# Sending the feed-forward scales to all partitions in five column pieces instead of one transfer

## The chip, the cores and the metric

The kernel runs on all 8 NeuronCores of one Trainium2 chip, as one launch. Nothing passes between the cores: cores 2s and 2s+1 both work on sequence s of four, each ends with 256 of its 512 tokens. The metric is the device time of the slowest core in microseconds (us). Engines are called as the profile calls them: PE (matmul), DVE (vector), ACT (scalar), POOL (GpSimd), SP (the queue that issues nearly all DMAs).

## The reference

Two transformer layers on top of a token bias. The part that matters here is the feed-forward of the first layer, whose weights are quantised row by row, and the attention ahead of it, beside which the kernel prepares those weights:

```python
h = h + _L0_attn_ref(_layernorm(h), ...)      # 16 heads, 512 tokens, latent keys and values
h = h + _L0_ffn_ref(_layernorm(h), w_gate_up, w_down)
...
scale = jnp.maximum(jnp.max(jnp.abs(v), axis=axis, keepdims=True) / 127.0, 1e-8)
q = jnp.clip(jnp.round(v / scale), -127.0, 127.0) * scale      # v: a row of w_gate_up (2816 x 512) or w_down (512 x 1408)
```

## The kernel before, in words

The program has five stages: embedding and projections, **attention of the first layer** (the functions that begin with `a_`), its feed-forward (`f_`), the second attention, the second feed-forward. Each engine runs its own list of instructions, written out by hand in program order, and waits on semaphores; a barrier of all engines stands between stages. What follows takes place in the attention stage, in a loop over 16 heads, and at its end.

Beside the heads the feed-forward weights are prepared. Pieces of them go through a ring FW of three buffers (L723 to L760). In heads 0 to 5 DVE takes the largest magnitude of 30 pieces, five in a head. In head 6 it works out one scale for each of 3328 weight rows, and its reciprocal. SP stores both to a small DRAM tensor `scale_scr`: row 0 the scales, row 1 the reciprocals (L815, L816). Since the weights are used transposed, a scale has to stand along the columns, alike in all 128 partitions, so SP loads a row of `scale_scr` back into SW, with every partition reading the same row (L819). From head 7 on POOL multiplies the pieces by SW, three in a head, 27 in all (`weight_mul`, L856), and one head later DVE rounds them (`weight_round`, L861) into W1Q and W2Q, which frees the ring buffer. The first 16 pieces are of w1T: 704 columns each, piece j using columns 704c to 704c+703 of SW with c = j mod 4. The other 11 are of w2T and use the last 512 columns. SW row 0 is loaded once all 27 are done (L823), and DVE uses it in the feed-forward stage (L1595, L1597, L1619).

The order around it:

- **SP** in head h (`a_sync`): WQ of head h (L278, as soon as POOL has split head h-1's), for even h WR (L282), then `weight_sync(h)`: three ring loads of pieces that head h-1 will multiply (L760, each waits until DVE has freed a buffer, so the third waits for the third rounding of head h-1), three loads WVO for sums that ACT takes (L789), and then what h asks for. SP runs a step ahead: its h = 8 stands beside head 7, its h = 9 beside head 8.
- **POOL** in head h (`a_pool`): four normalisations of the probabilities PR (L1031, for token tiles 0 to 3), three multiplications (L856), the split of head h+2's weights WQ into WH and WL (L290, L292), for even h the split of WR (L301, L303).
- **DVE** in head h (`a_dve`): maxima (L1081), reciprocals (L1087), roundings between them, then low halves (L1053, L1010, L1095), and the rotation of the queries (L1062, L1065, L1068, L1074).
- **ACT**: exponentials (L1183), copies, and the sums over WVO (L795), in order, between copies of the turned probabilities (L1172).
- **PE** transposes the normalised tiles (L1285, L1288), so it waits for POOL's normalisations of tiles 0 and 1 once in a head.

Of the kernel before, what the change touches and what calls it, by code (L numbers as in the profile page):

```python
# [18 lines left out]
P = 128  # L19
# [18 lines left out]
ROWS1, ROWS2 = 2 * INTER, D  # L38
# [62 lines left out]
def tower_kernel(nc, a, out):  # L101
    ctx = ExitStack()
    with ctx:
        def sb(name, shape, dt=F32, c=ctx, side="left"):
            return c.enter_context(nc.sbuf_tensor(name, shape, dt, side=side))

        def sem(name, c=ctx):
            return c.enter_context(nc.semaphore(name))
# [610 lines left out]
        CUT, RING = INTER // 2, 3  # L719
# [3 lines left out]
        SW = sb("SW", [P, ROWS1 + ROWS2], F32, arena_f, "right")  # L723
# [4 lines left out]
        scale_scr = nc.dram_tensor("scale_scr", [2, ROWS1 + ROWS2], F32, kind="Internal").ap()  # L728
        fw_in = [sem("fw_in%d" % i) for i in range(RING)]
        fw_used = sem("fw_used"); fw_max = sem("fw_max"); fw_scale = sem("fw_scale"); fw_scr = sem("fw_scr")  # L730
        fw_rows = sem("fw_rows"); fw_mul = sem("fw_mul")
        NATURAL = T1 + 2 * T2
        TURNED = KT * 4 + IT

# [1 line left out]
        PEAKS, SCALE_AT, MULS = 5, 6, 3  # L736
        MULS_AT = NH - TURNED // MULS

        def ring_cols(i):

            if i < NATURAL:
                return D if i < T1 else CUT
            return CUT if i - NATURAL < KT * 4 else D
# [53 lines left out]
        def head_pieces(h):  # L797

            if 1 <= h <= SCALE_AT:
                return range(PEAKS * (h - 1), PEAKS * h)  # L800
            return head_muls(h - 1)

        def weight_sync(eng, h):

            for i in head_pieces(h):
                ring_load(eng, i)
            for i in head_sums(h - 1):
                sum_load(eng, i)
            scr = [scale_scr[r:r + 1, c0:c1].rearrange("o (p t) -> (o p) t", p=P)
                   for r in range(2) for c0, c1 in ((0, ROWS1), (ROWS1, ROWS1 + ROWS2))]  # L810
            if h == SCALE_AT + 1:

                eng.wait_ge(fw_scale, 2)
                for r in range(2):
                    eng.dma_start(scr[2 * r], FSC[:, r, 0:T1]).then_inc(fw_scr, 16)  # L815
                    eng.dma_start(scr[2 * r + 1], FSC[:, r, T1:]).then_inc(fw_scr, 16)  # L816
            if h == SCALE_AT + 2:
                eng.wait_ge(fw_scr, 64)
                eng.dma_start(SW[:, :], scale_scr[1:2].to_broadcast([P, ROWS1 + ROWS2])).then_inc(fw_rows, 16)  # L819
            if h == NH:  # L820

                eng.wait_ge(fw_mul, TURNED)
                eng.dma_start(SW[:, :], scale_scr[0:1].to_broadcast([P, ROWS1 + ROWS2])).then_inc(fw_rows, 16)  # L823

        def weight_peak(eng, i):

# [23 lines left out]
        def weight_mul(eng, i):  # L850

            w = FW[:, i % RING, 0:ring_cols(i)]
            eng.wait_ge(fw_in[i % RING], 16 * (i // RING + 1))
            if i == NATURAL:
                eng.wait_ge(fw_rows, 16)
            eng.tensor_tensor(w, w, piece_rows(i)[0], ALU.mult).then_inc(fw_mul, 1)  # L856

        def weight_round(eng, i):
# [5 lines left out]
        def head_muls(h):  # L864

            if h < MULS_AT:
                return range(0)
            return range(NATURAL + MULS * (h - MULS_AT), NATURAL + MULS * (h + 1 - MULS_AT))
# [716 lines left out]
        def f_dve(eng):  # L1585
# [39 lines left out]
            fx_dve(eng, 1)  # L1625
            attention_residual(eng, 3)
            eng.memset(VB[:, :, :, HD:HD + 1], 1.0).then_inc(ones_ready, 1)
            eng.wait_ge(fw_rows, 32)
            fx_dve(eng, 2)

            def step(n, u, on):
# [834 lines left out]
```

## Time and profile before

| | us |
|---|---|
| median of 3 runs (lowest, highest) | 532.88 (532.42, 533.64) |
| the profiled execution | 531.6 |
| its span, first to last instruction of its slowest core (core 4) | 529.8 |
| spans of the eight cores | 516.2 to 529.8 |

The profiled execution is 1.3 us below the median. All rows, unless a core is named, are those of core 4; times in them are us from the start of the span. The page puts PE at 88% busy, DVE 70%, ACT 48%, POOL 37%. In a timeline row stand start, length, engine, line, operation, output<-inputs and, in brackets, the time for which the engine stood idle before it and what ended that. "x3" is three instructions of one line in a row, their length together.

### The profile page before, as it was taken

To read this page: it belongs to the slowest core of one execution; us is meant where nothing else is said; L and a number is where in the kernel's file an instruction comes from. 1 tells how busy PE (TensorE), PEld (TensorE's weight loads), DVE (VectorE), ACT (ScalarE), POOL (GpSimd) and SP (SyncE) were. 2 spreads that over 40 slices of the span, in tenths; PEclk is the share of its full clock that TensorE was granted. 3 is DMA by queue.
4 is the path that set the end of the run, shared out by engine and by line. 5 is a ranking of instruction groups with operands and counts; after the bars stand their busy time and mean duration, and the time that the engine had idled before them with its cause. 6 is when DMAs were issued, how large, how long until landed. Compare 5 with 4: busy or idle time off the path is not lost.

```text
span 529.8 us, 7908 instructions; the slowest of 8 cores (516.2 to 529.8 us)
## 1 busy us (share of the span) xinstructions
PE 468.8 (88%) x2740; PEld 341.9 (65%) x2740; DVE 369.3 (70%) x787; ACT 256.6 (48%) x582; POOL 194.9 (37%) x252
## 2 busy tenths in 40 slices
PE   3799988679999889799999999789898969999896
PEld 1345455557777677678778888545444448999473
DVE  5995422878888887888788856677576767885353
ACT  3254355244445555554655555323323578885153
POOL 0011124043442435567565664673333402330111
PEclk9989999879999999998888888878789999998999
DMA  7962584244545658366434443483000004551001
GB/s 216 274 183 57 150 244 127 76 110 114 128 110 140 164 149 217 98 172 144 117 109 148 115 136 100 169 241 116 0 0 1 1 1 159 160 163 38 0 1 40
DMA packets 36406, 62.10 MB, mean 117 GB/s; under 512 B 3984, under 2 KB 17296, under 8 KB 36112
## 3 DMA queue, kind: packets, MB, share of 16 engines
q1 hardware_dynamic: 36224, 61.35, 40.5%
q10 hardware_dynamic: 144, 0.26, 0.3%
q8 instruction: 22, 0.36, 0.3%
q14 instruction: 16, 0.13, 0.1%
HBM read 57.90 MB, written 3.70 MB: 116 GB/s over the span
## 4 chain that ended last, share of the span: by engine, by line
PE 49%; DVE 24%; ACT 11%; DMA 6%; issue 3%; POOL 3%; SPq 2%; PEldq 1%; POOLq 0%; ACTq 0%; PEld 0%; DVEq 0%
PE PS L1229 6%; PE PS L1231 5%; PE PS L1230 5%; DVE QPF L1065 4%; DVE QPS L1074 4%; PE PS L2089 4%; PE PS L624 3%; PE PS L650 3%; DVE NMX L1081 3%; DMA wqk_scr<-WQKE 3%; PE PS L1556 3%; ACT PR L1183 2%; PE PS L1755 2%; PE PS L1781 2%; PE PS L1756 2%
## 5 line engine op out<-in xcount | busy, mean ns | idle before, releaser
L1031 POOL TENSOR_SCALAR PR<-PR,RSUM 128x128 f32<-128x128 f32 (+1 forms) x64 | 35.0, 555 | 92.7 <-DVE RSUM L1087 92.5
L1183 ACT ACTIVATE PR<-PS,NMX 128x128 f32<-128x128 f32 (+1 forms) x64 | 33.5, 526 | 55.8 <-DVE NMX L1081 55.6
L856 POOL TENSOR_TENSOR FW<-FW,SW 128x704 f32<-128x704 f32 (+1 forms) x27 | 44.6, 1678 | 5.4 <-DMA SW<-scale_scr 4.8
L1229 PE MATMUL PS<-OPS,QNH 128*128 128x128 f32 (+1 forms) x64 | 26.6, 415 | 13.6 <-ACT PR L1183 9.4
L1172 ACT ACTIVATE PTH<-PS 128x256 fp32r<-128x256 f32 (+2 forms) x48 | 23.5, 490 | 27.5 <-PE PS L1288 27.5
L948 POOL TENSOR_SCALAR GW<-GW,WSC 128x1024 f32<-128x1024 f32 x16 | 18.6, 1164 | 46.6 <-DMA GW<-in_c_fc 28.3
L1095 DVE TENSOR_TENSOR PTL<-PS,PTH 128x256 fp32r<-128x256 f32 (+2 forms) x48 | 26.5, 552 | 8.6 <-ACT PTH L1172 8.1
L2089 PE MATMUL PS<-VB,PT 128*128 128x33 f32 x256 | 30.1, 273 | 0.8 <-DVE RS L1936 0.8
L2089 PEld LDWEIGHTS PS<-VB,PT 128*128 128x128 f32 x256 | 29.8, 192 | 1.3 <-issue 1.2
L1081 DVE TENSOR_REDUCE NMX<-PS 128x1 f32<-128x128 f32 (+1 forms) x64 | 29.3, 478 | 0.6 <-PE PS L1276 0.5
L1229 PE MATMUL PS<-VOH,OTH 128*128 128x512 f32 x64 | 27.1, 424 | 1.6 <-DVE OTL L1103 1.6
L1065 DVE TENSOR_TENSOR QPF<-PS,TRIG 32x256 f32<-32x256 f32 x64 | 26.9, 420 | 2.0
L795 ACT ACTIVATE WVO<-WVO 128x512 f32<-128x512 f32 x32 | 20.0, 626 | 16.4 <-DMA WVO<-in_c_projT 8.3
L609 PE MATMUL PS<-WKV,WQN 128*128 128x128 f32 x96 | 15.3, 299 | 13.9 <-DMA WOT<-in_woT 9.1
L1231 PE MATMUL PS<-VOH,OTL 128*128 128x512 f32 x64 | 26.5, 414 | 0.0
L1288 PE MATMUL PS<-CST,PR 128*128 128x128 f32 x144 | 25.5, 289 | 1.1 <-DVE PTL L1095 0.9
L1230 PE MATMUL PS<-VOL,OTH 128*128 128x512 f32 x64 | 26.4, 412 | 0.0
L1229 PE MATMUL PS<-PTH,OPS 128*128 128x256 f32 (+1 forms) x66 | 22.5, 341 | 3.6 <-DVE PTL L1095 3.6
L1087 DVE RECIPROCAL RSUM<-SUM 128x1 f32<-128x1 f32 x64 | 8.8, 156 | 23.4 <-ACT PR L1183 23.2
L624 PE MATMUL PS<-MSK,TAB 128*32 128x512 bf16 x384 | 23.8, 386 | 0.9 <-DVE MSK L497 0.9
L609 PEld LDWEIGHTS PS<-WKV,WQN 128*128 128x128 f32 x96 | 12.9, 205 | 17.4 <-DMA WOT<-in_woT 9.1
L1229 PE MATMUL PS<-OPS,WH 128*128 128x512 f32 x48 | 22.0, 457 | 2.1 <-DVE OTL L1103 2.1
(252 smaller groups left out, 1416.3 us busy)
## 6 DMA issues: line engine op xcount, KB each, us to landing
FW<-in_w_gate_up SPq DMA_DIRECT2D x22, 256.0 KB, 3.1
FW<-in_w1T SPq DMA_DIRECT2D x16, 352.0 KB, 3.4
WOT<-in_woT SPq DMA_DIRECT2D x16, 256.0 KB, 5.0
WVO<-in_c_fc SPq DMA_DIRECT2D x16, 256.0 KB, 5.3
WVO<-in_c_projT SPq DMA_DIRECT2D x16, 256.0 KB, 4.7
GW<-in_c_fc SPq DMA_DIRECT2D x8, 512.0 KB, 3.9
GW<-in_c_projT SPq DMA_DIRECT2D x8, 512.0 KB, 3.7
SW<-scale_scr SPq DMA_DIRECT2D x2, 1664.0 KB, 9.2
```

Of the source, the lines that this page charges most:

```text
L609: mm = eng.matmul(PS[:, QK_BANK, k * P:(k + 1) * P], WQN[:, u, k * P:(k + 1) * P], WKV[:, u, 0, :], start=True, stop=True)
L624: mm = eng.matmul(PS[32 * r:32 * r + 32, n % 2, :], TAB[:, part, q, :], MSK[:, q, r * S:(r + 1) * S], start=(q == 0 and part == 0), stop=( ...
L856: eng.tensor_tensor(w, w, piece_rows(i)[0], ALU.mult).then_inc(fw_mul, 1)
L1031: eng.tensor_scalar(PR[:, i, 0:(i + 1) * P], PR[:, i, 0:(i + 1) * P], RSUM[:, u, i:i + 1], 1.0, ALU.mult, ALU.mult).then_inc(pn_ready, 1)
L1065: eng.tensor_tensor(QPF[other:other + ROPE // 2, :], rope_psum(j)[r:r + ROPE // 2, :], TRIG[r:r + ROPE // 2, 1, q], ALU.mult).then_inc(qp_ ...
L1081: eng.tensor_reduce(NMX[:, u, i:i + 1], PS[:, bank, col:col + (i + 1) * P], AX, ALU.max, negate=True)\
L1095: eng.tensor_tensor(PTL[:, 0:i + 1, i * P:(i + 1) * P], PS[:, PTB, col:col + (i + 1) * P].rearrange("p (k q) -> p k q", q=P), PTH[:, 0:i + ...
L1183: eng.activation(PR[:, i, 0:(i + 1) * P], PS[:, bank, col:col + (i + 1) * P], ACT.Exp, bias=NMX[:, u, i:i + 1], accum_out=SUM[:, u, i:i + ...
L1229: eng.matmul(out, lhs[0], rhs[0], start=start, stop=False, skip_group_check=skip)
L1230: eng.matmul(out, lhs[0], rhs[1], start=False, stop=False, skip_group_check=skip)
L1231: return eng.matmul(out, lhs[1], rhs[0], start=False, stop=stop, skip_group_check=skip)
L2089: mm = eng.matmul(PS[:, 6 + m % 2, r * (HD + 1):(r + 1) * (HD + 1)], PT1[:, m % 3, r, c * P:(c + 1) * P], VB[:, c, hp, :], start=(c == 0), ...
```

## The change

`fw_rows`, one semaphore, becomes five. A new function `scale_rows` loads given pieces of a row of `scale_scr`: pieces 0 to 3 of 704 columns (352 KB over all partitions), piece 4 of 512 (256 KB). Row 1 is loaded as pieces 0, 1, 2 at the place where the whole was, and as pieces 3, 4 one head later, behind that head's ring loads and sum loads. Row 0 is loaded as 0, 1 in SP's head 14, 2, 3 in head 15, and 4 at the end. Each multiplication waits for its own piece.

```diff
-        fw_rows = sem("fw_rows"); fw_mul = sem("fw_mul")
+        fw_rows = [sem("fw_rows%d" % c) for c in range(5)]; fw_mul = sem("fw_mul")
...
+        def scale_rows(eng, row, *chunks):
+            for c in chunks:
+                q = slice(c * CUT, min((c + 1) * CUT, ROWS1 + ROWS2))
+                eng.dma_start(SW[:, q], scale_scr[row:row + 1, q].to_broadcast([P, q.stop - q.start])).then_inc(fw_rows[c], 16)
...
             if h == SCALE_AT + 2:
                 eng.wait_ge(fw_scr, 64)
-                eng.dma_start(SW[:, :], scale_scr[1:2].to_broadcast([P, ROWS1 + ROWS2])).then_inc(fw_rows, 16)
+                scale_rows(eng, 1, 0, 1, 2)
+            if h == SCALE_AT + 3:
+                scale_rows(eng, 1, 3, 4)
+            if h == NH - 2:
+                eng.wait_ge(fw_mul, KT * 4)
+                scale_rows(eng, 0, 0, 1)
+            if h == NH - 1:
+                scale_rows(eng, 0, 2, 3)
             if h == NH:
                 eng.wait_ge(fw_mul, TURNED)
-                eng.dma_start(SW[:, :], scale_scr[0:1].to_broadcast([P, ROWS1 + ROWS2])).then_inc(fw_rows, 16)
+                scale_rows(eng, 0, 4)
...
-            if i == NATURAL:
-                eng.wait_ge(fw_rows, 16)
+            eng.wait_ge(fw_rows[(i - NATURAL) % 4 if i < NATURAL + KT * 4 else 4], 16)
...
-            eng.wait_ge(fw_rows, 32)
+            for c in range(5):
+                eng.wait_ge(fw_rows[c], 32)
```

SP's list from its h = 8 to the start of its h = 10 (the loads named WQ, WR, FW, WVO are those above), as the difference of the two kernels:

```order
 L278 DMA WQ<-wqk_scr 128x384 [waits wl_ready]
 L282 DMA WR<-in_wpe 128x3x128 [waits rl_ready]
 L760 DMA FW<-in_w1T 128x704 [waits fw_used] x3
 L789 DMA WVO<-in_c_fc 128x512 [waits gs_used,vo_ready_pool] x3
-L819 DMA SW<-scale_scr 128x3328 [waits fw_scr]
+L807 DMA SW<-scale_scr 128x704 [waits fw_scr]
+L807 DMA SW<-scale_scr 128x704 x2
 L278 DMA WQ<-wqk_scr 128x384 [waits wl_ready]
 L760 DMA FW<-in_w1T 128x704 [waits fw_used] x3
 L789 DMA WVO<-in_c_fc 128x512 [waits gs_used,vo_ready_pool] x3
+L807 DMA SW<-scale_scr 128x704
+L807 DMA SW<-scale_scr 128x512
```

The fourth and fifth piece move behind six loads, of which the third ring load waits for a rounding of head 8. POOL's list after the change, from the multiplications of head 7 to those of head 8 and the split behind them:

```order
93 L869 TENSOR_TENSOR FW<-FW,SW 128x704 [waits fw_rows0,fw_in0]
94 L869 TENSOR_TENSOR FW<-FW,SW 128x704 [waits fw_rows1,fw_in1]
95 L869 TENSOR_TENSOR FW<-FW,SW 128x704 [waits fw_rows2,fw_in2]
96 L290 TENSOR_SCALAR WH<-WQ 128x384 [waits qn_ps,wq_loaded1]
97 L292 TENSOR_TENSOR WL<-WQ,WH 128x384 [waits wh_ready]
98 L1044 TENSOR_SCALAR PR<-PR,RSUM 128x128 [waits rs_ready]
99 L1044 TENSOR_SCALAR PR<-PR,RSUM 128x256 [waits rs_ready]
100 L1044 TENSOR_SCALAR PR<-PR,RSUM 128x384 [waits rs_ready]
101 L1044 TENSOR_SCALAR PR<-PR,RSUM 128x512 [waits rs_ready]
102 L869 TENSOR_TENSOR FW<-FW,SW 128x704 [waits fw_rows3,fw_in0]
103 L869 TENSOR_TENSOR FW<-FW,SW 128x704 [waits fw_rows0,fw_in1]
104 L869 TENSOR_TENSOR FW<-FW,SW 128x704 [waits fw_rows1,fw_in2]
```

The order of POOL's work is as before; of these six multiplications only the first waited for SW before, and now the fourth waits for a piece (`fw_rows3`) that SP issues in head 8. The third place is SP's list at heads 14 and 15:

```order
 L760 DMA FW<-in_w2T 128x512 [waits fw_used] x3
 L789 DMA WVO<-in_c_projT 128x512 [waits gs_used,vo_ready_pool] x3
+L807 DMA SW<-scale_scr 128x704 [waits fw_mul]
+L807 DMA SW<-scale_scr 128x704
 L278 DMA WQ<-wqk_scr 128x384 [waits wl_ready]
 L760 DMA FW<-in_w2T 128x512 [waits fw_used] x3
 L789 DMA WVO<-in_c_projT 128x512 [waits gs_used,vo_ready_pool] x2
+L807 DMA SW<-scale_scr 128x704 x2
 L760 DMA FW<-in_w2T 128x512 [waits fw_used] x3
-L823 DMA SW<-scale_scr 128x3328 [waits fw_mul]
```

Two pieces now stand ahead of the last WQ, that of head 15, and two ahead of the last ring loads.

## Rows read from the trace of the kernel before

**Rows 1.** Timeline, POOL, heads 7, 8 and the start of 9.
```profile
218.09 5.36 POOL L856 TENSOR_TENSOR FW<-FW,SW 128x704 f32<-128x704 f32 x3 [4.77 <-DMA SW<-scale_scr]
226.20 1.42 POOL L1031 TENSOR_SCALAR PR<-PR,RSUM 128x128 f32<-128x128 f32 x3 [1.02 <-DVE RSUM L1087]
...
230.94 5.48 POOL L856 TENSOR_TENSOR FW<-FW,SW 128x704 f32<-128x704 f32 x3
237.82 0.60 POOL L290 TENSOR_SCALAR WH<-WQ 128x384 fp32r<-128x384 f32 x1 [1.40 <-DMA WQ<-wqk_scr]
...
241.38 1.39 POOL L1031 TENSOR_SCALAR PR<-PR,RSUM 128x128 f32<-128x128 f32 x3
```

**Rows 2.** Timeline, DVE, heads 7 to 9.
```profile
220.99 2.74 DVE L1074 TENSOR_TENSOR QPS<-QPF,QPS 64x256 fp32r<-64x256 f32 x2 [0.20 <-ACT QPS L1164]
...
224.29 1.27 DVE L861 TENSOR_SCALAR W1Q<-FW 128x704 bf16<-128x704 f32 x1
...
229.91 0.51 DVE L861 TENSOR_SCALAR W1Q<-FW 128x704 bf16<-128x704 f32 x1
...
237.62 1.07 DVE L1074 TENSOR_TENSOR QPS<-QPF,QPS 64x256 fp32r<-64x256 f32 x2 [0.20 <-ACT QPS L1164]
```

**Rows 3.** Two DVE lines over all heads: lengths in ns, shortest/median/longest.
```profile
L1068 DVE TENSOR_TENSOR QPF<-QPF,QPC x16: 425/426/1659, 94.8 to 297.1; 128x256 f32<-128x256 f32 x16
...
L1010 DVE TENSOR_TENSOR VOL<-WVO,VOH x8: 680/1254/1725, 231.6 to 332.8; 128x512 fp32r<-128x512 f32 x8
```

**Rows 4.** Timeline, SP, beside head 8 (length: that of the issuing).
```profile
225.59 5.18 SPq L760 DMA_DIRECT2D FW<-in_w1T  x3
230.87 1.33 SPq L789 DMA_DIRECT2D WVO<-in_c_fc  x3
232.25 0.42 SPq L278 DMA_DIRECT2D WQ<-wqk_scr  x1
```

**Rows 5.** DMAs issued in 206:218: count, size, us from issue to landing.
```profile
SW<-scale_scr SPq DMA_DIRECT2D x1, 1664.0 KB, 11.1
WVO<-in_c_fc SPq DMA_DIRECT2D x1, 256.0 KB, 6.4
```

**Rows 6.** The same of 230:239, then the page's median of all FW<-in_w1T.
```profile
WVO<-in_c_fc SPq DMA_DIRECT2D x3, 256.0 KB, 5.2
...
WQ<-wqk_scr SPq DMA_DIRECT2D x1, 192.0 KB, 5.5
...
FW<-in_w1T SPq DMA_DIRECT2D x16, 352.0 KB, 3.4
```

**Rows 7.** Stretches: length, busy time of PE, PEld, DVE, ACT, POOL, clock, DMA, GB/s.
```profile
233.00:235.00 2.00, 2.00 (x15) 1.68 (x13) 1.91 (x6) 0.00 (x0) 2.00 (x2) 1.00 0.99 289
```

**Rows 8.** Timeline, PE, its first transposition of head 9.
```profile
242.27 0.35 PE L1285 MATMUL PS<-CST,PR 128*128 128x128 f32 x1 [0.25 <-POOL PR L1031]
```

**Rows 9.** Timeline, ACT and DVE, late in head 9.
```profile
251.50 0.63 ACT L795 ACTIVATE WVO<-WVO 128x512 f32<-128x512 f32 x1 [3.75 <-DMA WVO<-in_c_fc]
...
252.75 0.69 DVE L1095 TENSOR_TENSOR PTL<-PS,PTH 128x512 fp32r<-128x512 f32 x1 [1.30 <-ACT PTH L1172]
```

**Rows 10.** Stretches of core 0, columns as in rows 7.
```profile
219.00:220.00 1.00, 0.00 (x0) 0.00 (x0) 0.97 (x2) 0.73 (x4) 0.92 (x2) 1.00 0.00 0
...
222.00:223.00 1.00, 0.99 (x6) 0.58 (x4) 0.84 (x2) 0.13 (x1) 0.52 (x1) 0.50 0.79 295
```

**Rows 11.** Timeline, heads 13 and 14: POOL, then PE.
```profile
312.15 0.52 POOL L290 TENSOR_SCALAR WH<-WQ 128x384 fp32r<-128x384 f32 x1 [1.25 <-DMA WQ<-wqk_scr]
...
313.91 1.42 POOL L1031 TENSOR_SCALAR PR<-PR,RSUM 128x128 f32<-128x128 f32 x3
...
316.62 0.31 PE L1285 MATMUL PS<-CST,PR 128*128 128x128 f32 x1
```

**Rows 12.** Timeline, the end of the stage and SW's first use in the next.
```profile
337.14 0.33 SPq L823 DMA_DIRECT2D SW<-scale_scr  x1
...
349.61 0.75 DVE L1595 SCALAR_TENSOR_TENSOR GS<-PS,LNS,SW 128x512 f32<-128x512 f32 x1
```

## The prediction

> **What bounds the kernel now.** The part that changes lies in the attention stage, so I read POOL's timeline over heads 7 to 9 first, then asked of each engine who waits for POOL there. In the timeline of POOL [rows 1] the reader is to see three things. The three multiplications of head 7 run at 218.09, after POOL has stood idle for 4.77 us since 213.32, because SW had not landed. Those of head 8 run at 230.94 with no wait. And POOL's load differs between the two heads: after head 7 it is done in time and waits 1.02 us for DVE before it normalises at 226.20, but after head 8 it goes without a pause from its splits into the normalisation at 241.38, and PE, which transposes the first two tiles at 242.27, has just waited 0.25 us for it [rows 8]. So POOL has 1.0 us to spare at the end of head 7 and nothing at the end of head 8, where it also splits WR (even heads only).
>
> If POOL was in time after head 7, what does its idle time cost? The answer is in DVE's rows. The multiplications, moved late, lie on top of DVE's rotation. L1068 takes 425 ns undisturbed and once 1659 ns [rows 3], the pair of L1074 2.74 us against 1.07 in head 8, the first rounding 1.27 us against 0.51 later [rows 2]. Together 1.23 + 1.67 + 0.76 = 3.66 us, and the chain of work that ended last runs through these DVE instructions, since PE's next scores need the rotated queries.
>
> The Trainium skill says why, in "SBUF — State Buffer", section "SBUF: two separate sides": VectorE and GpSimd share a pair of ports, held by one instruction to its end, so a VectorE instruction with two SBUF inputs waits out a GpSimd one. The 1659 ns agree with this: L1068 reads two tiles of SBUF, and it grew by about the rest of one multiplication.
>
> **Part 1: pieces 0 to 2 for head 7.** The whole load moved 1664 KB and took 11.1 us from issue to landing; the WVO load issued half a microsecond before it took 6.4 [rows 5], so about 212.8 is when the load's own bytes began to land last. At 289 GB/s, which the DMA engines moved in a loaded stretch [rows 7], 352 KB are 1.2 us. Piece 0 lands at about 214.1, pieces 1 and 2 at 1.2 us each behind it, faster than POOL multiplies (1.8 us each, 5.36 for three [rows 1]). The multiplications then run from 214.1 to 219.5 in place of 218.1 to 223.5, about 4 us earlier. Of the 3.66 us of stretched DVE work, this gives back all but what takes its place: L1010 now falls among the multiplications as it does in most later heads, 680 ns undisturbed against a median of 1254 and a longest of 1725 [rows 3], for which I take 0.9, and the splits of POOL behind them touch L1074 as in head 8, for which I take 0.35. Gain: 3.66 - 1.25 = 2.4 us. Bounds: 1.2 (the third multiplication still meets L1068) and 3.7 (nothing takes its place). The two extra issues on SP, 0.42 us each like the one of WQ [rows 4], delay the WQ behind them, which POOL first needs at the end of head 7; the bytes ahead of it are fewer than before. Nothing.
>
> **Part 2: piece 3 comes behind head 8's loads.** The fourth multiplication, the first of head 8, uses columns 2112 to 2815, which is piece 3. Before, that piece had long been there. Now SP issues it only behind its third ring load, which waits for the rounding that DVE ends at 229.91 + 0.51 = 230.42 [rows 2], and behind three sum loads issued from 230.87 to 232.20 [rows 4]. It goes out where WQ stood, at 232.25. POOL is ready for it at 230.94. So POOL waits at least 1.3 us for the issue alone, plus the landing. For the landing: WQ, 192 KB in that very place, took 5.5 us [rows 6]; piece 3 is 160 KB larger, 0.55 us at 289 GB/s [rows 7]. It lands at 232.25 + 6.05 = 238.3. Bounds: 3.4 us, the median of a ring load of the same 352 KB [rows 6], gives 235.65; 11.1 us, that of the whole [rows 5], gives 243.35. I take 238.3, since the row it rests on has the same place and the same loads ahead.
>
> From there POOL's work is a fixed chain: three multiplications 5.48 us, then from the start of the split at 237.82 to the normalisation at 241.38 another 3.56 [rows 1]. The 1.40 us for which it waited for WQ go, since WQ (behind pieces 3 and 4, 608 KB, 2.1 us) lands while it multiplies. 238.3 + 5.48 + 3.56 = 247.35, against 241.38: the normalisation of head 9 is **6.0 us late**, with nothing to spare, so PE, ACT and DVE of head 9 stand still for it (bounds 3.3 and 11.0). The idle time of head 7 has not been removed, it has been moved one head on, to the head where POOL has no slack.
>
> What comes back: the other engines use the pause. DVE's roundings of head 9 need only the multiplications, which end at 243.8, and not the late tiles, so SP sends that head's loads at the old time, and WVO lands near 251.5 as before, when ACT now needs it 6 us later. ACT waited 3.75 us for it, and through ACT's order DVE waited 1.30 us [rows 9]. That 1.3 goes (bounds 0.5 and 2.0, with POOL also ahead in head 9).
>
> What comes on top: a PE that stands still is slowed afterwards. On core 0 PE has no matmul from 219 to 220 at clock 1.00, and at 222 to 223 the granted clock is 0.50, which is 1.2 GHz of 2.4 [rows 10]. A pause of 6 us should do the same on every core, just when PE makes the next latent queries. I take 1.0 us (bounds 0, since core 4 kept its clock through head 7, and 1.5).
>
> **Part 3: row 0 in three places.** Ahead of the last WQ stand two pieces now, 704 KB. WQ landed at 312.15 [rows 11]; 704 KB at 289 GB/s are 2.4 us, so the split starts at 314.5 and, 1.76 us later as before (312.15 to 313.91), the normalisation of head 14 at 316.3. Its first two tiles take under a microsecond, so PE gets them at 317.1 against 316.62 [rows 11]: **+0.5 us** (0 to 1.5). Pieces 2 and 3 go out in head 15 with nothing urgent behind them. The wait for 16 multiplications ahead of the first piece is long fulfilled, they are done in head 12. The last load shrinks from 1664 to 256 KB. That is worth nothing: the whole went out at 337.14, and DVE first uses it at 349.61 [rows 12], 12.5 us later, more than the 11.1 us of the slower of the two loads. The cover would be gone only if it took over 12 us. Four more semaphore waits on DVE and one per multiplication on POOL: nothing that shows beside 1.8 us.
>
> **Sum.** -2.4 + 6.0 - 1.3 + 1.0 + 0.5 = +3.8 us. Against the profiled execution (531.6, span 529.8) that is 535.4, and against the median of the runs, 1.3 us above it, **536.7**.
>
> **Rivals.** (a) The pieces land quickly, at 3.4 us. POOL's lateness is 3.3, the pause is too short to cost clock, and 0.5 remains at head 14: -2.4 + 3.3 - 1.3 + 0.5 = +0.1, so 533.0, no difference. For it speaks the row of ring loads [rows 6], against it that those have at most one load ahead of them, and the WVO loads ahead of piece 3 themselves take 5.2.
>
> "DMA: Bandwidth & Descriptors" of the Trainium skill, section "Anatomy of one DMA — SWDGE (gpsimd) path", gives about 2.0 us plus the bytes at 436 GB/s, fitted for another issuing path; by an estimate from it, 352 KB land in 2.8 us, and POOL would be only 2.7 us late. The 11.1 us of the whole load here, against 5.9 by that rule, speak for a queue that has to drain first.
>
> (b) **Faster.** The gain of head 7 comes whole, 3.66, and piece 3 lands at 3.4 us with 1.3 given back: -3.7 + 3.3 - 1.3 + 0 = -1.7, so 531.2. It is one mechanism, DVE freed of POOL in head 7, and it decides where the lateness is under 3.66 + 1.3 = 5.0, so from a landing under 5 us on. (c) **Much slower.** The eight cores all send these loads at once, and piece 3 takes 8.5 to 11.1 us: +2.5 to +5 on the forecast, 539.2 to 541.7. The whole load's 11.1 speaks for it, but most of that is its own size. (d) The stall in head 7 stays as it is because the pieces queue behind WVO, and the only effect is part 2 and 3: +6.2, 539.1.
>
> **How the numbers follow.** Forecast 0.62, its own range 534.3 to 539. (a) 0.15, (b) 0.12, (c) 0.06, (d) 0.05. From 531.8 to 540.5 the range holds the forecast, (a), (d) and part of (b) and (c). A difference of 0.2%, 1.07 us, is about what measuring this kernel can tell from none. Faster: (b) and a little of (a), 0.14. Same: most of (a) and the low end of the forecast, 0.15. Slower: the rest, 0.71.
>
> **What would show it.** Right: POOL's wait for SW ahead of head 7's multiplications is about 0.8 us in place of 4.77; a new one of 6 to 8 us stands ahead of those of head 8; PE waits 4 to 6 us for POOL's PR at head 9's L1285 and its clock falls behind it; L1068 of head 7 is back at 0.43 to 0.9; ACT's wait for WVO in head 9 is gone; WQ of head 15 lands 2 us later. Wrong: if piece 3 lands within 4 us of its issue, or if PE's wait at head 9 is under 3 us, the time is not above 534; if head 7 is not shorter, it is above 538.

## The result, and the profile after

| | before | after |
|---|---|---|
| median (lowest, highest), same chip | 533.64 (532.42, 538.24) | 546.81 (540.18, 551.23) |
| ratio, 95% interval | | 1.0202 (1.0128 to 1.0276), +10.8 us (6.8 to 14.7) |
| profiled execution, its span and slowest core | 531.6, 529.8, core 4 | 540.18, 538.3, core 2 |
| timed once more (`e10_after_again`, below) | 535.24 | 542.17; ratio 1.0109 (1.0050 to 1.0168), +5.8 us (2.7 to 9.0) |

The medians are over all executions; the ratios, and the differences in us beside them, compare only those in which no half of the chip was held back by a lower granted clock (two of the five of `after` in the first row).

Slower, as forecast, but by more than the forecast 3.8 us. To see where, I cut the attention stage of all eight cores into heads: a head's **period** runs from the start of POOL's first normalisation (the row L1031 of before, L1044 of after) to that of the next head. Medians of the eight cores, in us:

| head | 5 | 6 | 7 | 8 | 9 | 10 | 11 | 12 | 13 | 14 | sum |
|---|---|---|---|---|---|---|---|---|---|---|---|
| before | 14.9 | 13.7 | 17.1 | 15.6 | 14.6 | 15.5 | 14.7 | 14.3 | 12.4 | 11.1 | 143.8 |
| after | 14.6 | 13.5 | 14.2 | 23.1 | 14.8 | 15.1 | 14.5 | 14.3 | 15.8 | 11.7 | 151.6 |
| difference | -0.3 | -0.2 | -2.8 | +7.5 | +0.2 | -0.4 | -0.2 | 0.0 | +3.4 | +0.6 | +7.8 |

The differences are those of the unrounded medians. Three places hold it: head 7 wins 2.8, head 8 loses 7.5, heads 13 and 14 lose 4.0. The sum, 7.8, is close to the difference of the two slowest spans, 538.3 - 529.8 = 8.5, but that nearness is partly chance: the medians of the eight spans differ by 4.7 (524.5 and 529.2), since the rest of the program varies by some us between executions. The head table is therefore what the rest goes by.

The page of after: the span, then POOL's row of multiplications (busy, mean ns, idle before it and by whom).

```profile
span 538.3 us, 7938 instructions; the slowest of 8 cores (525.4 to 538.3 us)
...
L869 POOL TENSOR_TENSOR FW<-FW,SW 128x704 f32<-128x704 f32 (+1 forms) x27 | 43.1, 1620 | 15.5 <-DMA SW<-scale_scr 11.6
```

That is 11.6 us of waiting for SW on this core. Before, head 7's wait was all there was, 4.1 to 6.2 us on the eight cores (4.77 in [rows 1]). The timeline of POOL on core 2, heads 7 to 9, shows where it stands now:

```profile
213.40 5.33 POOL L869 TENSOR_TENSOR FW<-FW,SW 128x704 f32<-128x704 f32 x3 [1.75 <-DMA SW<-scale_scr]
...
221.54 1.42 POOL L1044 TENSOR_SCALAR PR<-PR,RSUM 128x128 f32<-128x128 f32 x3 [1.02 <-DVE RSUM L1100]
...
236.22 5.21 POOL L869 TENSOR_TENSOR FW<-FW,SW 128x704 f32<-128x704 f32 x3 [9.89 <-DMA SW<-scale_scr]
241.40 0.51 POOL L290 TENSOR_SCALAR WH<-WQ 128x384 fp32r<-128x384 f32 x1
...
244.80 2.33 POOL L1044 TENSOR_SCALAR PR<-PR,RSUM 128x128 f32<-128x128 f32 x4
```

These answer to [rows 1]. Head 7's multiplications start 1.75 us after POOL is free, not 4.77; head 8's, which had no wait, now have 9.89, and everything behind them goes without a pause into the normalisation of head 9. The waits of the eight cores in head 8 are 7.4 to 11.2 us, median 9.6.

What POOL waits for, on the same core: SP's issues beside head 8, then the DMAs issued in that stretch (count, size, us from issue to landing), which answer to [rows 4, 6].

```profile
220.94 5.18 SPq L760 DMA_DIRECT2D FW<-in_w1T  x3
226.22 1.33 SPq L789 DMA_DIRECT2D WVO<-in_c_fc  x3
227.59 0.90 SPq L807 DMA_DIRECT2D SW<-scale_scr  x2
228.54 0.65 SPq L278 DMA_DIRECT2D WQ<-wqk_scr  x1
```

```profile
WVO<-in_c_fc SPq DMA_DIRECT2D x3, 256.0 KB, 4.9
SW<-scale_scr SPq DMA_DIRECT2D x1, 352.0 KB, 8.5
SW<-scale_scr SPq DMA_DIRECT2D x1, 256.0 KB, 9.8
WQ<-wqk_scr SPq DMA_DIRECT2D x1, 192.0 KB, 9.8
WR<-in_wpe SPq DMA_DIRECT2D x1, 192.0 KB, 9.6
```

Piece 3 went out 1.37 us behind the first WVO load, as WQ had in [rows 4], but landed after 8.5 us. On the eight cores it is 6.0 to 9.8, median 8.2. Core 4, on whose rows the 6.05 us of the prediction rest, is the one that shows 6.0.

PE in and after the hole (its last matmul of head 8, the first transposition of head 9, two products of different age), and the stretches around it (length, busy time of PE, PEld, DVE, ACT, POOL, clock, DMA share, GB/s). They answer to [rows 8, 10].

```profile
236.68 0.23 PE L1289 MATMUL PS<-MASKB,IDB 128*128 128x128 bf16 x1
245.94 0.48 PE L1298 MATMUL PS<-CST,PR 128*128 128x128 f32 x1 [9.04 <-POOL PR L1044]
...
247.07 0.63 PE L1243 MATMUL PS<-OPS,WH 128*128 128x512 f32 x1
...
250.61 0.39 PE L1243 MATMUL PS<-VOL,OTH 128*128 128x512 f32 x1
```

```profile
238.00:240.00 2.00, 0.00 (x0) 0.00 (x0) 2.00 (x2) 0.00 (x0) 2.00 (x2) 1.00 0.01 4
240.00:242.00 2.00, 0.00 (x0) 0.00 (x0) 1.07 (x5) 1.16 (x3) 1.92 (x3) 0.50 0.49 107
...
250.00:252.00 2.00, 2.00 (x12) 1.61 (x10) 0.79 (x2) 1.12 (x2) 2.00 (x2) 0.94 0.76 268
```

PE has nothing for 9.0 us (5.5 to 9.2 on the eight cores), its granted clock is at 0.50 (1.2 of 2.4 GHz) from 240 on, as it is on all eight behind this wait, and the nine query products that come first, of which the 247.07 row is one, start 0.43 us apart where those at the full clock start 0.23 us apart: from 246.50 to 250.38 they take 3.88 us, not 9 x 0.23 = 2.1.

DVE on core 2, heads 7 and 8, against [rows 2, 3]:

```profile
216.73 0.43 DVE L1081 TENSOR_TENSOR QPF<-QPF,QPC 128x256 f32<-128x256 f32 x1
...
218.08 1.57 DVE L1087 TENSOR_TENSOR QPS<-QPF,QPS 64x256 fp32r<-64x256 f32 x2 [0.20 <-ACT QPS L1177]
...
220.22 0.69 DVE L874 TENSOR_SCALAR W1Q<-FW 128x704 bf16<-128x704 f32 x1
...
237.93 1.97 DVE L874 TENSOR_SCALAR W1Q<-FW 128x704 bf16<-128x704 f32 x1 [3.63 <-POOL FW L869]
```

In head 7 the rotation is free of POOL again: 0.43 us here for what took 1.66 on core 4 before, 1.57 for 2.74, 0.69 for 1.27, together 2.98 of the 3.66 us. The last row is the reverse side in head 8, which the prediction did not see: DVE runs its list in order, and the rounding of piece 3 stands in it ahead of maxima and reciprocals, so DVE too stands 3.63 us, and its roundings then meet POOL and take 1.97 us.

Last, head 13 on core 2: POOL's split and normalisation, PE's first transposition of head 14, SP's issues of the stretch, and the landing of that head's WQ. The first two answer to [rows 11].

```profile
321.44 0.51 POOL L290 TENSOR_SCALAR WH<-WQ 128x384 fp32r<-128x384 f32 x1 [4.71 <-DMA WQ<-wqk_scr]
...
323.13 2.23 POOL L1044 TENSOR_SCALAR PR<-PR,RSUM 128x128 f32<-128x128 f32 x4
...
324.01 0.33 PE L1298 MATMUL PS<-CST,PR 128*128 128x128 f32 x1 [2.12 <-POOL PR L1044]
...
312.71 0.90 SPq L807 DMA_DIRECT2D SW<-scale_scr  x2
313.65 0.59 SPq L278 DMA_DIRECT2D WQ<-wqk_scr  x1
```

```profile
WQ<-wqk_scr SPq DMA_DIRECT2D x1, 192.0 KB, 7.7
```

POOL waits 4.71 us for WQ (median of the cores 4.8, before 1.9), and PE now waits for POOL on six of eight cores, 1.3 to 5.0 us, where it waited on none.

### The profile page after: what moved, and what is told of

It reads as the page before. It is cut to its first block, busy times and chain, and to the rows that moved or that the text cites. A ratio compares the mean times of both kernels' runs of the same rounds, so it can differ in the third digit from the quotient of the medians.

```text
span 538.3 us, 7938 instructions; the slowest of 8 cores (525.4 to 538.3 us)
## 1 busy us (share of the span) xinstructions
PE 461.4 (86%) x2734; PEld 337.6 (63%) x2740; DVE 365.4 (68%) x787; ACT 256.1 (48%) x582; POOL 193.5 (36%) x252
## 4 chain that ended last, share of the span: by engine, by line
PE 41%; DVE 28%; ACT 9%; DMA 8%; POOL 6%; issue 5%; PEldq 1%; SPq 1%; POOLq 0%; ACTq 0%; PEld 0%; DVEq 0%
PE PS L2103 5%; DVE QPF L1078 4%; PE PS L1242 4%; PE PS L1243 3%; PE PS L1244 3%; DVE QPS L1087 3%; PE PS L650 3%; DMA WQ<-wqk_scr 3%; PE PS L2091 3%; DVE NMX L1094 3%; PE PS L624 2%; PE PS L1569 2%; ACT PR L1196 2%; DVE MSK L497 2%; PE PS L2079 2%
## 5 line engine op out<-in xcount | busy, mean ns | idle before, releaser
L1044 POOL TENSOR_SCALAR PR<-PR,RSUM 128x128 f32<-128x128 f32 (+1 forms) x64 | 35.1, 557 | 92.8 <-DVE RSUM L1100 92.7
L869 POOL TENSOR_TENSOR FW<-FW,SW 128x704 f32<-128x704 f32 (+1 forms) x27 | 43.1, 1620 | 15.5 <-DMA SW<-scale_scr 11.6
L1108 DVE TENSOR_TENSOR PTL<-PS,PTH 128x256 fp32r<-128x256 f32 (+2 forms) x48 | 26.6, 554 | 12.4 <-ACT PTH L1185 12.0
L2103 PEld LDWEIGHTS PS<-VB,PT 128*128 128x128 f32 x256 | 33.3, 210 | 1.2 <-issue 1.0
L2103 PE MATMUL PS<-VB,PT 128*128 128x33 f32 x256 | 33.3, 288 | 0.8 <-DVE RS L1950 0.8
L1242 PE MATMUL PS<-VOH,OTH 128*128 128x512 f32 x64 | 26.0, 406 | 2.0 <-DVE OTL L1116 2.0
L624 PE MATMUL PS<-MSK,TAB 128*32 128x512 bf16 x384 | 25.3, 403 | 2.4 <-DVE MSK L497 2.4
L1301 PE MATMUL PS<-CST,PR 128*128 128x128 f32 x144 | 24.7, 282 | 3.0 <-DVE PTL L1108 2.9
L1939 DVE TENSOR_REDUCE NM<-PS 128x2 f32<-128x1024 f32 x16 | 19.5, 1221 | 9.5 <-PE PS L2079 9.4
L609 PE MATMUL PS<-WKV,WQN 128*128 128x128 f32 x96 | 14.8, 293 | 12.4 <-DMA WOT<-in_woT 10.0
L1243 PE MATMUL PS<-VOL,OTH 128*128 128x512 f32 x64 | 25.3, 396 | 0.0
L1301 PEld LDWEIGHTS PS<-CST,PR 128*128 128x128 f32 x144 | 18.2, 145 | 8.3 <-issue 3.6
```

The costliest lines, as they stand in the source:

```text
L624: mm = eng.matmul(PS[32 * r:32 * r + 32, n % 2, :], TAB[:, part, q, :], MSK[:, q, r * S:(r + 1) * S], start=(q == 0 and part == 0), stop=( ...
L1044: eng.tensor_scalar(PR[:, i, 0:(i + 1) * P], PR[:, i, 0:(i + 1) * P], RSUM[:, u, i:i + 1], 1.0, ALU.mult, ALU.mult).then_inc(pn_ready, 1)
L1108: eng.tensor_tensor(PTL[:, 0:i + 1, i * P:(i + 1) * P], PS[:, PTB, col:col + (i + 1) * P].rearrange("p (k q) -> p k q", q=P), PTH[:, 0:i + ...
L1242: eng.matmul(out, lhs[0], rhs[0], start=start, stop=False, skip_group_check=skip)
L1243: eng.matmul(out, lhs[0], rhs[1], start=False, stop=False, skip_group_check=skip)
L1301: mm = eng.transpose(PS[:, PTB, col + k * P:col + (k + 1) * P], PR[:, i, k * P:(k + 1) * P], ident)
```

## The experiments

All kernels keep what is computed, but for one, named below. Periods are medians of eight cores in one traced execution each; "wait" is POOL's for SW in head 8, "piece 3" its landing (lowest to highest). Where there is a ratio, it stands against the kernel before on the same chip; the other kernels ran once, or (e7) too unevenly for one. In kernels that leave heads 7 and 8 as they were (before, e1, e7), head 7 still varies from 17.1 to 17.9 us, so a difference of half a microsecond in one head shows little.

| kernel | head 7 | head 8 | head 13 | head 14 | sum, 5 to 14 | wait | piece 3 | ratio (95%) |
|---|---|---|---|---|---|---|---|---|
| before | 17.1 | 15.6 | 12.4 | 11.1 | 143.8 | none | | |
| after | 14.2 | 23.1 | 15.8 | 11.7 | 151.6 | 9.6 | 8.2 (6.0-9.8) | 1.0202 (1.0128-1.0276) |
| e10_after_again | 14.8 | 23.8 | 15.8 | 10.9 | 152.5 | 10.4 | 9.0 (7.3-10.5) | 1.0109 (1.0050-1.0168) |
| e1_row0_only | 17.3 | 15.7 | 15.9 | 11.6 | 147.9 | none | | 1.0100 (1.0058-1.0141) |
| e2_row1_only | 14.2 | 22.8 | 12.5 | 11.0 | 146.9 | 9.4 | 8.0 (7.1-9.7) | 1.0105 (1.0037-1.0173) |
| e3_five_together | 14.3 | 15.6 | 12.3 | 10.7 | 138.8 | none | | 0.9963 (0.9932-0.9994) |
| e9_five_again | 14.6 | 15.9 | 12.3 | 10.9 | 140.1 | none | | 0.9930 (0.9889-0.9972) |
| e4_plain_source | 14.0 | 22.2 | 15.7 | 11.7 | 150.2 | 8.7 | 7.3 (5.8-8.7) | |
| e5_ahead_of_sums | 14.1 | 16.5 | 12.5 | 11.1 | 141.0 | none | | 1.0102 (0.9963-1.0242) |
| e6_ahead_of_sums8 | 14.2 | 19.5 | 12.6 | 11.0 | 144.3 | 6.0 | 6.0 (4.8-8.4) | |
| e7_row0_behind_wq | 17.9 | 16.0 | 12.9 | 11.6 | 146.2 | none | | |
| e8_piece3_alone | 14.7 | 24.0 | 12.0 | 11.0 | 149.2 | 10.5 | 9.1 (6.9-9.3) | |
| e11_smaller_piece | 14.5 | 23.8 | 12.1 | 10.8 | 149.0 | 10.5 | 9.1 (7.4-10.5), 192 KB | |
| e12_behind_wq | 14.5 | 24.7 | 12.6 | 11.2 | 150.9 | 11.4 | 9.5 (6.7-11.6) | |

**The change in its parts.** `e1_row0_only` is the kernel before with only row 0 in three places:

```diff
+            if h == NH - 2:
+                eng.wait_ge(fw_mul, KT * 4)
+                scale_rows(eng, 0, 0, 1)
+            if h == NH - 1:
+                scale_rows(eng, 0, 2, 3)
             if h == NH:
                 eng.wait_ge(fw_mul, TURNED)
-                eng.dma_start(SW[:, :], scale_scr[0:1].to_broadcast([P, ROWS1 + ROWS2])).then_inc(fw_rows, 16)
+                scale_rows(eng, 0, 4)
```

> The kernel before with only row 0 of the scales loaded in three places (pieces 0, 1 in SP's head 14, pieces 2, 3 in head 15, piece 4 at the end); row 1 is loaded whole as before. Theory 1, the two parts of the change cost separately and this one costs through WQ of head 15, which queues behind 704 KB: POOL waits 3 to 5 us for WQ in head 13, the step from POOL's normalisation of head 13 to that of head 14 grows from 12.4 us (median of the cores) to about 15.9, and the time is 3 to 4.5 us above the kernel before. Theory 2, the prediction's small price: +0.5 us, and the 3.5 us seen in head 13 of the changed kernel follow from the disturbance in head 8, not from this edit.

The time is 537.12 against 532.22, +1.0%. Its head 13 is 15.9 us, as in after, with heads 7 and 8 as before. On its core 4, the timelines of POOL and PE in heads 13 and 14, then the DMAs issued in 301:305:

```profile
312.21 0.51 POOL L290 TENSOR_SCALAR WH<-WQ 128x384 fp32r<-128x384 f32 x1 [5.94 <-DMA WQ<-wqk_scr]
...
314.79 0.48 PE L1296 MATMUL PS<-CST,PR 128*128 128x128 f32 x1 [4.06 <-POOL PR L1042]
```

```profile
WQ<-wqk_scr SPq DMA_DIRECT2D x1, 192.0 KB, 7.9
```

So the part that was priced at 0.5 us costs 4, and it needs nothing of the rest of the change for that.

`e2_row1_only` is after with row 0 as one transfer at the end, as before. `e3_five_together` is that, with all five pieces of row 1 in the place of the old single transfer:

```diff
             if h == SCALE_AT + 2:
                 eng.wait_ge(fw_scr, 64)
-                scale_rows(eng, 1, 0, 1, 2)
-            if h == SCALE_AT + 3:
-                scale_rows(eng, 1, 3, 4)
+                scale_rows(eng, 1, 0, 1, 2, 3, 4)
```

> The changed kernel with row 0 loaded whole at the end, as before; row 1 in pieces 0, 1, 2 and, a head later, 3, 4. Theory 1: head 7 is 2.8 us shorter, head 8 7.4 us longer, nothing at head 13: +4 to +5.5 us against the kernel before. Theory 2 (the part at heads 14 and 15 is harmless): all of the loss of the change, +8 to +11 us.

> As the run before it, but all five pieces of row 1 are issued together in SP's head 8, where the whole load was. If piece 3's place is what costs: POOL waits 0.2 to 1.8 us for SW in head 7 and not at all in head 8, head 7 takes 14.2 us (17.1 before) and head 8 15.6 as before, so -2 to -3 us against the kernel before. If instead splitting itself costs (five issues, WQ of head 9 behind them, more DMA traffic in one burst), head 8 or 9 is longer and the time is within 1 us of before.

e2 has after's heads 7 and 8 and before's heads 13 and 14, and is 1% slower (537.58). e3 keeps head 7's gain and loses nothing: 529.35 against 532.22. POOL on its core 0, heads 7 and 8, and the DMAs issued in 204:215 of that core:

```profile
209.66 5.48 POOL L862 TENSOR_TENSOR FW<-FW,SW 128x704 f32<-128x704 f32 x3
...
224.09 5.46 POOL L862 TENSOR_TENSOR FW<-FW,SW 128x704 f32<-128x704 f32 x3
```

```profile
SW<-scale_scr SPq DMA_DIRECT2D x4, 352.0 KB, 6.0
...
SW<-scale_scr SPq DMA_DIRECT2D x1, 256.0 KB, 8.5
```

Neither has a wait on this core; on the eight, head 7's is 0 to 2.5 us (4.1 to 6.2 before) and head 8 has none. The division is what helps: piece 0 is there while piece 4 is still on its way, and piece 3, wanted a head later, has some 10 us to spare. Timed once more, with after beside it on the same chip:

> The kernel of e3_five_together once more, on whatever chip this run gets, to see whether its gain over the kernel before (ratio 0.9963, 0.9932 to 0.9994) holds up. Theory 1 (the division of row 1 alone is worth the 3 us of head 7, both other parts of the change only cost): ratio 0.994 to 0.999, head 7's period 14.2 to 14.6 against 17.1 to 17.3, head 8's 15.6 as before, no wait for SW in head 8. Rival (the ratio was chance, the time is set elsewhere): ratio 0.999 to 1.004 with the same head periods.

> The changed kernel once more, on the same chip as the run ahead of it, so that both can be set against the same runs of the kernel before. Theory 1: it is 1.5 to 2.5% above the kernel before and 2 to 3% above the run ahead of it; in head 8 POOL waits 8 to 11 us for piece 3, whose landing takes 7.5 to 9 us at the median of the cores, and head 13 is 3 us longer than before. Rival (the landing of piece 3 on the first trace was an accident of that execution): landing near 6.0 at the median and a head 8 that is 5 us longer, not 7.5, and a ratio near 1.01.

532.46 (e9) and 542.17 (e10) against 535.24: e3's gain holds (-3.7 us, interval -5.9 to -1.5), and after's loss too, though it is smaller than first timed (the two intervals overlap) and below the 1.5% that was expected. Piece 3 lands at 9.0 us at the median, so the 8.2 of the first trace was no accident.

**Why does piece 3 take 8 us?** In `e4_plain_source` pieces 3 and 4 come from weights instead of the one row of `scale_scr`, so SW holds other numbers there and the first layer's quantised weights are not the right ones; the transfers keep size and place.

```diff
-                scale_rows(eng, 1, 3, 4)
+                eng.dma_start(SW[:, 3 * CUT:4 * CUT], a["w1T"][0:P, 3 * CUT:4 * CUT]).then_inc(fw_rows[3], 16)
+                eng.dma_start(SW[:, ROWS1:], a["w2T"][0:P, :]).then_inc(fw_rows[4], 16)
```

> The changed kernel, but pieces 3 and 4 of row 1 are filled from plain parts of the transposed weights, a row of its own for each partition, in place of one row of scales read by all 128; same bytes, same places, and the multiplications use these numbers. If reading one row 128 times is what makes piece 3 land late: it lands in about 6 us on every core as 352 KB behind the same loads should, in place of 6.0 to 9.8 (median of the eight cores 8.3), and POOL's wait in head 8 falls from 9.4 to 7 us. If it is the queue and the bytes of all cores: still 8 us and 9 us.

```profile
231.80 5.47 POOL L870 TENSOR_TENSOR FW<-FW,SW 128x704 f32<-128x704 f32 x3 [7.22 <-DMA SW<-in_w1T]
```

That is core 0, with the shortest wait of the eight; the median is 8.7. Piece 3 lands in 7.3 us at the median (5.8 to 8.7), where one row copied to all partitions took 8.0, 8.2 and 9.0 in e2, after and e10. About 1 us, then, seems to go with the kind of source (one trace, and the cores of the kernels overlap); some 7 us stay.

`e6_ahead_of_sums8` is e2 with pieces 3 and 4 issued between the ring loads and the WVO loads, `e5_ahead_of_sums` is e3 with all five there, one head earlier:

```diff
             for i in head_pieces(h):
                 ring_load(eng, i)
+            if h == SCALE_AT + 3:
+                scale_rows(eng, 1, 3, 4)
             for i in head_sums(h - 1):
                 sum_load(eng, i)
```

> As e2_row1_only (pieces 3 and 4 of row 1 a head later), but these two are issued between head 8's ring loads and its sum loads. This tells the share of the loads ahead. If piece 3 is late because it drains behind 768 KB of WVO: it is issued 1.4 us earlier and lands in 4 to 5 us in place of 8, so POOL waits 4 to 5 us in head 8 in place of 9.5, and head 8 takes 18 to 19.5 us in place of 22.8. If it is late because all loads in flight share the engines, those behind it too, it lands in 6 to 8 us and POOL waits 6 to 8.

> All five pieces of row 1 together, as in e3_five_together, but issued ahead of the three sum loads of that head instead of behind them; row 0 whole at the end. Theory: e3 still leaves 0.3 to 2.5 us of waiting for SW in head 7 on five cores, since the pieces drain behind WVO. Ahead of the sums no core waits for SW, but ACT's sums of head 7 get their WVO some 3 us later. If ACT's sums have that much room, the time is at or up to 0.2% below that of e3 (so 0.4 to 0.6% below the kernel before); if ACT's order carries the delay on to DVE's L1095, head 7 grows and the gain of e3 is given back.

e6, core 2, the DMAs of the stretch:

```profile
WVO<-in_c_fc SPq DMA_DIRECT2D x3, 256.0 KB, 7.2
FW<-in_w1T SPq DMA_DIRECT2D x1, 352.0 KB, 3.2
SW<-scale_scr SPq DMA_DIRECT2D x1, 352.0 KB, 5.0
SW<-scale_scr SPq DMA_DIRECT2D x1, 256.0 KB, 5.2
WQ<-wqk_scr SPq DMA_DIRECT2D x1, 192.0 KB, 8.5
```

Without the 768 KB of WVO ahead, piece 3 lands in 6.0 us at the median, 2.0 sooner than in e2, and head 8 is 3.3 us shorter (part of that is the earlier issue). WVO takes 7.2 in return, 8.3 at the median of the eight cores. So the loads ahead are a part of the delay, but not all: even first behind the ring loads it is not a load of 3 us, and 6.0 is nearer the second of the two expectations. The same move in e5 takes away the waits for SW that e3 had left in head 7, and yet gives nothing: ratio 1.0102, its interval on both sides of 1, and the sum of the heads 2.2 us above e3's.

`e8_piece3_alone` moves piece 4 to the first group, so only piece 3 goes out late. `e11_smaller_piece` moves the last 320 columns of piece 3 there instead; 384 columns, 192 KB, stay in WQ's old place:

```diff
-                scale_rows(eng, 1, 3, 4)
+                q = slice(3 * CUT, 3 * CUT + 384)
+                eng.dma_start(SW[:, q], scale_scr[1:2, q].to_broadcast([P, q.stop - q.start])).then_inc(fw_rows[3], 16)
+                scale_rows(eng, 1, 4)
```

> As e2_row1_only, but piece 4 of row 1 goes with pieces 0 to 2 in SP's head 8, so that piece 3 alone is issued late. If what is queued behind piece 3 also slows it, it lands about 1 us sooner than in e2 (7 us, not 8) and POOL's wait in head 8 falls from 9.5 to 8.5; if only what is ahead counts, nothing changes.

> e2_row1_only with piece 3 in two: its last 320 columns (160 KB) go out in head 8's first transfer group beside pieces 0 to 2, only its first 384 columns (192 KB, the size of the WQ that stood in this place before) go out in the later place, with piece 4 behind them as before; the multiplication waits for both. In e2 all 704 columns took 8.05 us there at the median of the cores, and WQ in that place 4.6 to 6.1 in the kernel before. If the bytes of the transfer itself set its landing (the prediction's working, but at the small rate at which this queue serves it), 192 KB land in 5 to 6.3 us, POOL waits 6.5 to 7.5 us in place of 9.5 and head 8 is 20 to 21 us. If the place behind the weights and the copying of one row to 128 partitions set it, whatever its size, it lands in 7.3 to 8.5 us and head 8 stays at 22 to 23.

Neither helps: 9.1 us for piece 3 alone, 9.1 for 192 KB. On core 0 of e11:

```profile
SW<-scale_scr SPq DMA_DIRECT2D x1, 192.0 KB, 7.4
```

The bytes of the piece do not set its landing: 160 KB fewer, which the prediction priced at 0.55 us, bought nothing. Nor did taking away the 256 KB behind it.

`e12_behind_wq` puts WQ back in its old place and sends pieces 3 and 4 behind it:

```diff
-            if h == SCALE_AT + 3:
-                scale_rows(eng, 1, 3, 4)
...
                     head_weights(eng, h % 2, h)
+                    if h == SCALE_AT + 4:
+                        scale_rows(eng, 1, 3, 4)
```

> e2_row1_only with pieces 3 and 4 of row 1 issued behind the WQ of head 10 instead of ahead of it, so that WQ again stands where it stood before the change, directly behind the ring and weight loads. In the kernel before it landed in 4.6 to 6.1 us there (median 5.7), and 192 KB of row 1 in the same place took 7.4 to 10.5 in e11. If it is the kind of read (one row copied to 128 partitions, as the 1 us that e4 saved suggests), WQ lands in 5 to 6.5 us and pieces 3 and 4 in 8 to 9. If it is how much stands behind in the same queue, that the engines serve at the same time (WR and 608 KB of pieces), WQ too takes 7 to 9 us. POOL's wait for piece 3 in head 8 is 9.5 to 11 us either way, head 8 some 23 us.

WQ lands in 6.0 to 9.1 us, median 7.6, against 4.6 to 6.1, median 5.7, on the eight cores of the kernel before; among the DMAs of the stretch on core 4:

```profile
SW<-scale_scr SPq DMA_DIRECT2D x1, 352.0 KB, 9.9
...
WQ<-wqk_scr SPq DMA_DIRECT2D x1, 192.0 KB, 9.1
```

So in head 8 even a load that stands ahead of the pieces is 2 us slower with them behind it. The shorter head 7 is not the reason: e3 and e9 have it too, and there WQ takes 5.5 and 5.8 us. The three WVO loads ahead of the same place say the same in every trace. Where no piece stands behind them, their median over the eight cores is 5.1 to 5.7 us (before, e1, e3, e9, e7); where one does, 5.9 to 7.3 (after, e2, e4, e8, e10, e11, e12). What stands behind is served beside what is ahead.

**Head 13.** `e7_row0_behind_wq` is e1 with pieces 0 and 1 of row 0 behind the last WQ:

```diff
-            if h == NH - 2:
-                eng.wait_ge(fw_mul, KT * 4)
-                scale_rows(eng, 0, 0, 1)
...
                     head_weights(eng, h % 2, h)
+                    if h == NH - 1:
+                        eng.wait_ge(fw_mul, KT * 4)
+                        scale_rows(eng, 0, 0, 1)
```

> As e1_row0_only, but pieces 0 and 1 of row 0 are issued right behind WQ of head 15 instead of right ahead of it. Theory WQ: e1's loss (1.0%) is WQ draining behind 704 KB, so with WQ ahead POOL waits 1.9 us for it as in the kernel before, head 13 takes 12.4 us and the time is within 0.2% of before. Theory sharing: the pieces slow what is in flight around them, WVO of the sums above all (core 4 of the changed kernel: ACT waits 3.35 us for WVO in head 13 and DVE's L1108 then 4.00); the position behind WQ then brings back only part, and the time stays 0.3 to 0.7% above before.

```profile
SW<-scale_scr SPq DMA_DIRECT2D x2, 352.0 KB, 6.5
...
WQ<-wqk_scr SPq DMA_DIRECT2D x1, 192.0 KB, 4.0
```

These are the DMAs issued in 304:308 of its core 4. Head 13 falls from 15.9 to 12.9 (before 12.4), and WQ lands in 4.0 to 6.1 us, median 5.2, against 7.6 in e1 and 4.8 before. Three of e1's 3.5 us in head 13 are therefore the place of 704 KB ahead of WQ; the half microsecond that is left may be their being there at all, but is no more than unchanged heads vary. Its own time, 540.35 beside 539.94 before, spreads from 531.98 to 556.79 and decides nothing.

## Why the prediction was right or wrong

**Right: the bound and the sign.** POOL's idle time of head 7 moved to head 8, where POOL has little slack, and PE, ACT and DVE stood still for it. The signs that it named are in the trace, two of them larger than it said: POOL's wait in head 7 is 0 to 1.75 us; the new one ahead of head 8's multiplications is 7.4 to 11.2, not 6 to 8; PE waits 5.5 to 9.2 us for PR, not 4 to 6, and its granted clock falls to 0.50 on all eight cores; L1068 (now L1081) is at 0.42 to 0.88; ACT's wait for WVO in head 9, 1.7 to 3.8 us before, is gone on all eight. The WQ of head 15 lands 3.4 us later, not 2.

**Part 1, right in mechanism and size.** Predicted -2.4, measured -2.8 (-2.8 in e3, -2.5 in e9 against the same head of before).

**Part 2, mechanism right, the landing mis-sized.** The term was "It lands at 232.25 + 6.05": measured 8.2 at the median of eight cores, 9.0 in the repetition. POOL waited 9.6 us, not 7.4, and head 8 grew by 7.5, not 6.0. (The wait is the larger, since POOL's own wait for WQ in that head, 1.3 us at the median before, went, and half of the cores had 1.0 us to spare ahead of head 9's normalisation, which core 4 had not.) The 6.05 were WQ's 5.5 plus bytes at 289 GB/s. The bytes were the wrong correction (e11: 192 KB take 9.1). The 5.5 itself was a row of another burst: with the two pieces added to it, even WQ takes 7.6 in its old place (e12) and the WVO loads ahead land later too, and a copied single row seems 1 us slower than a plain load (e4). Rival (c), with a chance of 0.06 and a landing of 8.5 to 11.1, came nearer to this than the forecast; its reason, that all eight cores send at once, was not tested. Core 4 of after shows 6.0, but it is the only one.

The Trainium skill, "DMA: Bandwidth & Descriptors", section "Two DMAs through the same engine are not ordered", says that in one queue of a DMA engine descriptors start in order but are pipelined, so that an earlier one may still be writing when a later one completes. The traces agree in both halves: what is moved ahead of other loads lands sooner (piece 3 in e6, WQ in e7), and WQ and WVO in head 8 take longer with pieces behind them (7.6 and 5.7 us for WQ, e12 and before).

**What comes back and on top: roughly right.** -1.3 and +1.0 were to leave -0.3 in head 9, +0.2 was measured. The slow products cost 3.88 - 2.1 = 1.8 us on core 2, above the 1.5 that the prediction allowed. How much of the rest DVE's blocked rounding took was not separated.

**Part 3, the step that failed most.** "+0.5 us (0 to 1.5)" was 3.4 + 0.6 = 4.0. Here the landing was sized well: 704 KB ahead of WQ made it land in 7.3 us against 4.8, 2.5 later where 2.4 were forecast. Three other things were missed.

First, SP issues WQ 0.9 us later, since two issues stand ahead, so WQ comes 3.4 us later in all, and POOL's period of head 13 grows by just that. The prediction had named those 0.42 us each for part 1 and forgot them here.

Second, the cover was read on a core that had it. Before, on core 0, POOL's normalisation and PE's transposition:

```profile
307.61 1.39 POOL L1031 TENSOR_SCALAR PR<-PR,RSUM 128x128 f32<-128x128 f32 x3
...
309.19 0.28 PE L1285 MATMUL PS<-CST,PR 128*128 128x128 f32 x1
```

There are 1.58 us between them. Where PE stands waiting, it starts 0.87 us after POOL, so the slack is 0.7; on core 4 it was 2.71 - 0.87 = 1.84 [rows 11]. All cores but 4 have 0 to 1.6, median 0.7. In that execution the granted clock was 0.81 on cores 4 and 5 from head 9 on and 1.00 on the other six, and these two are the ones with the large slack, as a PE would have that is itself late. The same stretch before, core 4 and then core 0, columns as in [rows 7]:

```profile
300.00:308.00 8.00, 7.78 (x37) 6.39 (x36) 5.71 (x17) 4.42 (x13) 3.64 (x6) 0.81 0.24 68
...
300.00:308.00 8.00, 6.71 (x45) 5.80 (x44) 3.77 (x10) 4.40 (x14) 5.48 (x7) 1.00 0.45 158
```

From PE's first transposition of head 13 to that of head 14 it is 13.0 us before and 15.7 after (medians): 2.7 more, which is 3.4 less the 0.7.

Third, the pause costs clock here as well, a term that the prediction had for head 9 only. On the five cores where PE waited 2.1 to 5.0 us, the granted clock then fell to 0.50; on core 1, after a wait of 1.27, it stayed at 1.00. About 2 us behind that wait, core 2 and then core 1:

```profile
326.00:328.00 2.00, 2.00 (x6) 1.51 (x6) 0.00 (x0) 0.32 (x1) 1.84 (x2) 0.50 0.87 332
...
319.00:321.00 2.00, 2.00 (x13) 1.60 (x11) 0.83 (x2) 1.12 (x2) 2.00 (x2) 1.00 0.81 279
```

PE's step from head 14 to head 15 is 13.0 to 13.5 us on those five, 11.6 on core 1, and was 11.6 at the median before. The same wait does not always do it: in e10 core 0 waited 2.2 us and kept 1.00. The medians of PE's two steps grow by 2.7 and 1.4, together the 4.0 of the head table within 0.1.

Core 4 shows one thing more. PE did not wait for POOL there, and yet its first transposition of head 14 came 1.9 us later after POOL's normalisation of head 13 than before: the WVO loads landed in 5.4 us, not 3.9, and ACT waited 3.35 us for them where it had waited 1.22. In the repetition (e10) this core's WVO loads took 3.2 to 4.5 us, so this is no regular cost.

**The sum.** By the head table, predicted: -2.4 + 6.0 - 0.3 + 0.5 = +3.8; measured: -2.8 + 7.5 + 0.2 + 4.0 = +8.9, less 1.1 in the other heads. Of the miss, 3.5 are part 3, 1.5 part 2, 0.5 head 9; part 1 gave 0.4 more than forecast. e1 and e2, the two parts apart, gave +4.1 and +3.1 in the sums and 1% each in time, and their sums add up to after's +7.8 within a microsecond.

**Open.** Why piece 3 of e8, with 256 KB fewer in the burst than in e2, lands no sooner, and what sets the 8 to 9 us: size, source and place were each varied, and none alone brings it back to WQ's 5.7. The cores issue their bursts within a few microseconds of each other; setting them apart was not tried.

## What to carry to other kernels

Dividing a transfer pays where its first consumer needs only a part (here 2 to 4 us, e3 and e9), and it pays without moving any piece. A piece that is moved later has to be priced in the burst it joins, from bursts of that size that the trace shows, with its issues and with the other members of the burst, which land later too. Each new wait of PE has to be asked whether the clock falls behind it. And slack is a property of a core; a cost covered by it has to be looked up on the core that has least, since the slowest core of one execution can owe its time to something else, here a granted clock of 0.81, beside which the slack stood.

## What the runs showed of the hardware

- The landing of a DMA in a burst hardly depended on its own size: 192 KB took 9.1 us, 352 KB 8.0 to 9.1 (e11, e2, e8), and four loads of 352, 256, 192 and 192 KB issued within 1.7 us took 8.5, 9.8, 9.8 and 9.6 us (core 2 of after).
- Loads behind can slow those ahead: in head 8 WQ from 5.7 to 7.6 us (e12) and the WVO loads from 5.1 to 5.9 and more (after). In head 13 WQ went only from 4.8 to 5.2 (e7).
- One row copied to 128 partitions took about 1 us longer than 128 different rows of the same size (8.2 and 7.3, after and e4, one trace each).
- An issue can take longer in a burst: SP took 1.75 us to issue one WQ on core 4 in after, against 0.42 [rows 4]. That is not of the change alone: in before, core 6 has one WQ of 1.83.
- Behind a wait of PE of 5.5 to 9.2 us the granted clock was at 0.50 on all eight cores of after (head 9); behind one of 1.27 us it stayed at 1.00 (core 1, head 14).
